# Eight indirect row transfers by GpSimd in place of one transfer by SyncE for the output weights of a two-layer transformer on eight cores

## The chip, the cores and the metric

The kernel runs on the 8 cores of one Trainium2 chip. Each core computes its share alone, and no data passes between cores. The metric is the device time of the slowest core, in microseconds (us).

## The reference, cut to what matters

Two transformer layers, each an attention and a feed-forward part with a layer norm ahead and a residual add behind, on an input of 2 batches x 1024 tokens x 256 channels, in float32.

```python
x = x + _L0_attn_ref(_layernorm(x), ...)   # relu linear attention, 8 heads of 32
x = x + _L0_ffn_ref(_layernorm(x), ...)    # two experts of 512, picked per token by argmax
x = x + _L1_attn_ref(_layernorm(x), ...)   # 16 heads, att is 128 x 128 over channels
x = x + _L1_ffn_ref(_layernorm(x), ...)    # ternary weights, 1024 hidden
...
def _L1_attn_ref(x, Wq, bq, Wk, bk, Wv, bv, Wo, bo):
    q = jnp.transpose((x @ Wq + bq).reshape(Bx, Tx, N_Q, N_HEADS), (0, 3, 2, 1))
    k = jnp.transpose((x @ Wk + bk).reshape(Bx, Tx, N_K, N_HEADS), (0, 3, 1, 2))
    v = jnp.transpose((x @ Wv + bv).reshape(Bx, Tx, N_V, N_HEADS), (0, 3, 2, 1))
    att = jax.nn.softmax(q @ k / math.sqrt(N_K), axis=-1)
    y = jnp.transpose(att @ v, (0, 2, 1, 3)).reshape(Bx, -1, N_V * N_HEADS)
    return y @ Wo + bo
```

`Wo` is 2048 x 256. It is used only in the third step, the attention of the second layer.

## The kernel before, in words

Every core works on one batch (four cores to a batch). It computes the first layer for all 1024 tokens of that batch, and of the second layer its own 4 heads and its own 256 tokens. Token `8 p + t` lies in partition `p`, tile `t`; there are TB = 8 tiles, worked on in PAIRS = 4 pairs. Matmul operands that need float32 accuracy are split in a high part (`_h`, rounded to the fp32r type, written by ScalarE) and a low part (`_l` = raw - high, a subtraction on VectorE or GpSimd), and TensorE adds the products high x high, high x low and low x high.

The order of each engine's work is written out by hand in four tables, PE_ORDER, ACT_ORDER, DVE_ORDER and POOL_ORDER. Each word is one stage, such as `T.1.2` (layer norm 1, pair 2: the transposes) or `H.1.3` (unit 1, quarter 3 of the hidden layer). An engine works strictly in its table's order and waits for semaphores ahead of instructions. SyncE (SP) issues the loads in the order of its own block. The stages that matter around the change:

- `S.k.p` (GpSimd, lines 489 to 501): 1/sqrt(variance) and the shift of layer norm k, pair p. `N.k.p` (lines 364 to 387) applies it and writes `xn`; on ScalarE for the pairs of norm 1. `T.k.p` turns `xn` with eight transposes on TensorE (L959), which ScalarE (L554, `xTh`) and VectorE (L706, `xTl`) bring to SBUF.
- `H.u.f` and `Y.u.q`: the two matmul stages of the experts (unit u is one expert on half of the tokens). H is evicted by ScalarE (L594, L595) and VectorE (`lH`, L359), and Y is added to `x` by VectorE (L793).
- `B.1.p` (GpSimd, L518): a bias row is added to pair p of `x`, after `xn` of that pair has been made. `mb.p` (VectorE, L783) waits for it.
- SyncE waits until the projection of layer 0 is complete (`pr_filled`, line 446), since the memory of `wo_raw` overlaps tiles of that stage, and then issues Wo (L447, 2 MB), the weights `k`, `q`, `v` (L430, 0.5 MB each) and `bvr` (L451).
- `W.wo3`, `W.wo0`, `W.wo1`, `W.wo2` (ScalarE, lines 528 to 531): each writes a quarter of `wo_h`. Each waits for `wo_in` >= 16, the whole of Wo.
- `wf` (GpSimd, `fold_wo`, lines 389 to 399) adds the eight tiles of Wo up in `scratch`, in four instructions at L394, L397 (two) and L399. TensorE's `ws` (L1100) multiplies the result with ones; it stands between `Y.1.0` and `fs` in PE_ORDER.
- `lW.wo0` and so on (L335) write the low parts of Wo, much later.

The places in the tables are these:

```python
PE_ORDER:   ... Y.0.0 H.1.1 H.1.2 H.1.3 T.1.2 T.1.3 Y.0.1 H.2.0 H.2.1 H.2.2 Y.1.0 ws fs H.2.3 ...
ACT_ORDER:  ... H.0.3 H.1.0 fa.3 W.wo3 N.1.2 N.1.3 T.1.2 T.1.3 H.1.1 H.1.2 H.1.3 W.wo0 W.k H.2.0 ...
DVE_ORDER:  ... lH.0.3 mk.0 mb.0 mk.1 Y.0.0 mb.1 T.1.2 T.1.3 lH.1.0 lH.1.1 ...
POOL_ORDER: ... lW.w1a.0 S.1.2 S.1.3 B.1.0 B.1.1 B.1.3 B.1.2 wf S.2.0 S.2.1 lW.wo0 ...
```

Of the kernel before, what the change touches and what calls it, by code (L numbers as in the profile page):

```python
# [70 lines left out]
"""  # L71
POOL_ORDER = """
S.0.0 S.0.1 B.0.1 S.0.2 lR.0.1 S.0.3 lW.w0a.1 lR.0.2 lR.0.3 B.0.2 bdiff B.0.0 B.0.3 lN.1 lN.2 lN.3 lW.w1b.0 S.1.0
S.1.1 lW.w0a.0 lW.w1b.1 lW.w0b.1 lW.w1a.0 S.1.2 S.1.3 B.1.0 B.1.1 B.1.3 B.1.2 wf S.2.0 S.2.1 lW.wo0 lW.k.1 lR.2.1
lW.k.0 lR.2.0 S.2.2 B.2.0 S.2.3 lW.wo1 lW.wo2 S.3.0 S.3.1 B.3.0
"""

# [27 lines left out]
def transformer(nc, x_in, wk, wq, wv, wproj, w0a, w0b, w1a, w1b, wo, qk, qq, qv, f1, f2, columns, rows, bv,  # L105
                out):
    with ExitStack() as ctx:
        def place(name, shape, dt, at):

            where = (at[0] + 31) // 32 * 32  # L110
            size = 4
            for n in shape[1:]:
                size *= n
            at[0] = where + size
            return nc.alloc_sbuf_tensor_at(name, shape, dt, offset=where)
# [8 lines left out]
        def sem(name):  # L124
            return ctx.enter_context(nc.semaphore(name))
# [100 lines left out]
        w_hi = {k: sem(f"weight_{k}_hi") for k in (*SPLIT, "wo")}  # L226
        w_lo = {k: sem(f"weight_{k}_lo") for k in (*SPLIT, "wo0", "wo1", "wo2", "wo3")}
        wo_in, f_in = sem("wo_loaded"), sem("ffn_loaded")
        half_set = sem("half_set")
        ones_set, row_ones = sem("ones_set"), sem("row_ones_set")  # L230
        dve_chain = sem("dve_chain")
        var_ready, rstd_ready, xn_ready = sem("var_ready"), sem("rstd_ready"), sem("xn_ready")
# [155 lines left out]

        def fold_wo(eng):

            eng.wait_ge(wo_in, 16)
            eng.wait_ge(f_abs, 4)
            w = raw["wo"]
            eng.tensor_tensor(fold, w[:, 0:2, :], w[:, 2:4, :], ALU.add).then_inc(folded, 1)  # L394
            for t in range(4, TB, 2):
                eng.wait_ge(folded, t // 2 - 1)
                eng.tensor_tensor(fold, fold, w[:, t:t + 2, :], ALU.add).then_inc(folded, 1)  # L397
            eng.wait_ge(folded, TB // 2 - 1)
            eng.tensor_tensor(fold[:, 0, :], fold[:, 0, :], fold[:, 1, :], ALU.add).then_inc(folded, 1)  # L399
# [27 lines left out]
        @block.sync  # L427
        def _(sp):
            def load(k, src):
                sp.dma_start(raw[k][:], src).then_inc(w_in[k], 16)  # L430

            load("wk", wk)
            sp.dma_start(x[:], x_in).then_inc(x_in_s, 16)
            load("wq", wq)
            sp.dma_start(cols[:], columns[:, P:]).then_inc(cols_in, 16)
            load("wv", wv)
            load("proj", wproj)
            load("w0a", w0a)
            sp.dma_start(rowc[:, 0:C], rows[0:C].partition_broadcast(P)).then_inc(bproj_in, 16)
            for k, src in (("w0b", w0b), ("w1a", w1a), ("w1b", w1b)):  # L440
                load(k, src)
            sp.dma_start(rowc[:, C:], rows[C:].partition_broadcast(P)).then_inc(rows_in, 16)
            sp.dma_start(f1raw[:], f1).then_inc(f_in, 16)
            sp.dma_start(f2raw[:], f2).then_inc(f_in, 16)

            sp.wait_ge(pr_filled, PAIRS)
            sp.dma_start(raw["wo"][:], wo).then_inc(wo_in, 16)  # L447
            for k, src in (("k", qk), ("q", qq), ("v", qv)):
                load(k, src)

# [8 lines left out]
        def _(pool):  # L459
# [62 lines left out]
        def _(act):  # L522
            act.wait_ge(ones_set, 1)
            for item in ACT_PLAN:
                kind, *at = item
                if kind == "W":
                    k, = at
                    if k[:-1] == "wo":
                        act.wait_ge(wo_in, 16)
                        ts = slice(2 * int(k[-1]), 2 * int(k[-1]) + 2)  # L530
                        nc.scalar.activation(wh["wo"][:, ts, :], raw["wo"][:, ts, :], ACT.Copy).then_inc(w_hi["wo"], 1)
                    elif k in centred:
                        act.wait_ge(centred[k], 1)
# [767 lines left out]
```

## Time and profile before

| | us |
|---|---|
| runs of the kernel before | 137.03 and 137.6, median 137.31 |
| span of the profiled execution (core 6, the slowest) | 134.9 |
| spans of the eight cores | 133.7 to 134.9 |
| median minus span | 2.4 |
| TensorE busy | 129.5 (96% of the span) |
| VectorE, ScalarE, GpSimd busy | 99.0, 77.4, 65.3 |

The profile is of one execution and shows it by its span, from the first to the last instruction; its whole device time is not listed beside the span, so the two runs stand for it, and the 2.4 us between are what lies ahead of the first and behind the last instruction. Times inside the profile are counted from the start of the span. In rows, PE is TensorE's matmuls, PEld its weight loads, DVE VectorE, ACT ScalarE, POOL GpSimd, SP or SPq SyncE, and L12 is line 12 of the kernel before. "Idle before <-X" names the work that ended an engine's wait. An issue row of a transfer shows the time that the issuing engine spent on it, while the time to landing runs from the issue until the semaphore says that all bytes are there.

### The profile page before, as it was taken

What the parts mean: (1) busy time and instruction counts of PE and PEld (TensorE: products, weight loads), DVE (VectorE), ACT (ScalarE), POOL (GpSimd) and SP (SyncE); (2) the same over time, 40 slices, a digit from 0 to 9 for tenths busy, and PEclk for the clock granted to TensorE, in tenths of its full rate; (3) what the DMA queues carried; (4) which work ended last, traced back from release to release, by engine and by line L of the source; (5) the groups of instructions that cost most, each with busy time, mean ns of one, the idle gap of its engine ahead of it and who ended that gap; (6) DMA issues with size and microseconds to landing.
All of it is one profiled execution on the core that took longest, in us unless ns stands there. A gap on an engine that the chain in (4) does not pass through costs nothing.

```text
span 134.9 us, 2471 instructions; the slowest of 8 cores (133.7 to 134.9 us)
## 1 busy us (share of the span) xinstructions
PE 129.5 (96%) x835; PEld 116.6 (86%) x835; DVE 99.0 (73%) x246; ACT 77.4 (57%) x147; POOL 65.3 (48%) x74
## 2 busy tenths in 40 slices
PE   6989999999999999999999999999999999998991
PEld 4769999998887989898979989999898888986990
DVE  2039999799875979655399998668398689986672
ACT  0075999985696499579913649905811047502720
POOL 4001278898679991399902079198980000015000
PEclk9999999999999999999999999999999999999999
DMA  4999999920003979600000000000000000000002
GB/s 121 240 300 260 291 348 265 325 92 5 0 2 78 287 278 291 239 1 0 0 5 0 2 0 0 5 0 0 0 0 0 5 0 0 0 0 5 5 0 78
DMA packets 3037, 11.91 MB, mean 88 GB/s; under 512 B 336, under 2 KB 848, under 8 KB 2384
## 3 DMA queue, kind: packets, MB, share of 16 engines
q1 hardware_dynamic: 3024, 11.74, 28.8%
q8 instruction: 7, 0.11, 0.3%
q14 instruction: 6, 0.05, 0.2%
HBM read 11.48 MB, written 0.26 MB: 87 GB/s over the span
## 4 chain that ended last, share of the span: by engine, by line
PE 79%; DVE 8%; DMA 6%; issue 2%; POOL 1%; ACT 1%; DVEq 0%; SPq 0%; ACTq 0%; POOLq 0%
PE ps L923 63%; PE ps L914 10%; DMA x<-in_x 6%; PE ps L959 3%; DVE den L747 1%; PE ps L1004 1%; DVE den L750 1%; DVE qk L407 1%; POOL rstd L492 1%; PE ps L938 1%; DVE stats L691 1%; DVE Q L416 1%; PE ps L1181 1%; PE ps L1100 1%; DVE rden L751 1%
## 5 line engine op out<-in xcount | busy, mean ns | idle before, releaser
L492 POOL TENSOR_TENSOR rstd<-mv,mhalf 128x2 f32<-128x2 f32 (+1 forms) x14 | 10.0, 713 | 43.5 <-DVE mv L697 43.5
L594 ACT ACTIVATE hh<-ps,cols 128x512 fp32r<-128x512 f32 x16 | 11.3, 707 | 10.1 <-PE ps L923 10.1
L518 POOL TENSOR_TENSOR x<-x,rowc 128x512 f32<-128x512 f32 x10 | 12.9, 1300 | 7.4 <-ACT xn L382 4.8
L691 DVE BATCH_NORM_STATS2 stats<-x 128x6 f32<-128x256 f32 x26 | 9.8, 416 | 7.1 <-DMA x<-in_x 6.8
L359 DVE TENSOR_TENSOR hl<-ps,hh 128x512 fp32r<-128x512 f32 x16 | 10.9, 688 | 5.3 <-ACT ps L595 5.0
L382 ACT ACTIVATE xn<-x,shift,rstd 128x256 f32<-128x256 f32 x14 | 7.6, 594 | 5.8 <-POOL shift L500 5.8
L595 ACT ACTIVATE ps<-ps,cols 128x512 f32<-128x512 f32 x16 | 10.9, 681 | 0.0
L554 ACT ACTIVATE xTh<-ps 128x512 fp32r<-128x512 f32 (+1 forms) x10 | 5.2, 558 | 8.4 <-PE ps L959 8.4
L938 PE MATMUL ps<-ones 128*128 128x512 f32 x25 | 8.5, 484 | 1.3 <-DVE ones L669 1.3
L706 DVE TENSOR_TENSOR xTl<-ps,xTh 128x512 fp32r<-128x512 f32 (+1 forms) x10 | 6.2, 632 | 3.6 <-ACT xTh L554 3.6
L793 DVE SCALAR_TENSOR_TENSOR x<-ps,mask,x 128x256 f32<-128x256 f32 x16 | 7.0, 477 | 2.5 <-PE ps L923 2.4
L923 PE MATMUL ps<-w0b_h,hh 128*128 128x256 f32 x32 | 8.2, 288 | 0.0
L348 POOL TENSOR_TENSOR xrl<-xn,xrh 128x512 fp32r<-128x512 f32 x5 | 6.0, 1203 | 4.5 <-ACT xrh L562 4.5
L923 PE MATMUL ps<-w1b_l,hh 128*128 128x256 f32 x32 | 8.0, 283 | 0.0
L923 PE MATMUL ps<-w1b_h,hh 128*128 128x256 f32 x32 | 8.0, 283 | 0.0
L923 PE MATMUL ps<-w0b_l,hh 128*128 128x256 f32 x32 | 8.0, 283 | 0.0
L335 POOL TENSOR_TENSOR wo_l<-wo_raw,wo_h 128x1024 fp32r<-128x1024 f32 x3 | 7.6, 2557 | 0.0
L914 PE MATMUL ps<-M,O 128*128 128x256 f32 x32 | 7.5, 382 | 0.1
L938 PEld LDWEIGHTS ps<-ones 128*128 128x128 f32 x25 | 5.5, 227 | 2.4 <-DVE ones L669 1.3
L914 PEld LDWEIGHTS ps<-M,O 128*128 128x128 f32 x32 | 5.8, 190 | 1.0 <-DVE M L739 0.3
L923 PE MATMUL ps<-wo_h,xrh 128*128 128x512 f32 x16 | 6.5, 404 | 0.0
L923 PE MATMUL ps<-wo_h,xrl 128*128 128x512 f32 x16 | 6.3, 395 | 0.0
(210 smaller groups left out, 416.9 us busy)
## 6 DMA issues: line engine op xcount, KB each, us to landing
wo_raw<-in_wo SPq DMA_DIRECT2D x1, 2048.0 KB, 10.0
x<-in_x SPq DMA_DIRECT2D x1, 1024.0 KB, 7.5
rowc<-in_rows SPq DMA_DIRECT2D x1, 1024.0 KB, 15.3
f1raw<-in_f SPq DMA_DIRECT2D x1, 1024.0 KB, 18.5
f2raw<-in_f SPq DMA_DIRECT2D x1, 1024.0 KB, 20.2
w0a_raw<-in_w0a SPq DMA_DIRECT2D x1, 512.0 KB, 9.0
w0b_raw<-in_w0b SPq DMA_DIRECT2D x1, 512.0 KB, 10.9
w1a_raw<-in_w1a SPq DMA_DIRECT2D x1, 512.0 KB, 12.6
```

Of the source, the lines that this page charges most:

```text
L335: eng.tensor_tensor(wl["wo"][:, ts, :], raw["wo"][:, ts, :], f32(wh["wo"][:, ts, :]), ALU.subtract).then_inc(w_lo[k], 1)
L359: eng.tensor_tensor(hl[u % 2][:, f, :], ps[:, 2 + i % HB, :], f32(hh[u % 2][:, f, :]), ALU.subtract).then_inc(h_lo[f], 1)
L382: last = eng.activation(xn[:, slot(k, p), i, :], x[:, t, :], ACT.Identity, bias=shift[:, n % 4, i:i + 1], scale=rstd[:, n % 4, i:i + 1])
L492: nc.gpsimd.tensor_tensor(rstd[:, n % 4, 0:w], mv[:, n % 4, 0:w, 1], mhalf[:, 0:w], ALU.pow).then_inc(rstd_ready, 1)
L518: nc.gpsimd.tensor_tensor(xs, xs, bias.to_broadcast([P, 2, C]), ALU.add).then_inc(biased, 1)
L594: nc.scalar.activation(hh[e][:, f, :], bank, func, bias=bias)
L595: nc.scalar.activation(bank, bank, func, bias=bias).then_inc(h_act, 1)
L691: last = nc.vector.bn_stats(stats[:, n % 8, i, 0:6], x[:, t, :])
L793: last = nc.vector.scalar_tensor_tensor(x[:, t + i, :], ps[:, q, i * C:(i + 1) * C], mask[:, t + i, u % 2:u % 2 + 1], x[:, t + i, :], ALU. ...
L914: last = mm(dst, a, b, start=(i == 0), stop=(i == len(terms) - 1))
L923: ins = mm(dst, a, b, start=first and i == 0, stop=last and i == len(terms) - 1)
L938: mm(ps[:, 1 if at[0] in (6, 7, 8) else 0, :], ones[:], ones[:].rearrange("p (a n) -> p a n", a=1).to_broadcast([P, 4, P]), start=True, st ...
```

## The change

SyncE no longer loads Wo. GpSimd makes a table of 128 x 8 row numbers at the start, column t of partition p holding 8 p + t, and after `S.1.3` it issues eight indirect transfers. Transfer t reads one number per partition and brings that row of Wo (seen as 1024 rows of 512 numbers, 2 KB) to tile t of `wo_raw`, 256 KB in all. Each transfer adds 16 to `wo_in`, so the readers wait for 128 instead of 16. The new stage is `gw` in POOL_ORDER. Nothing is changed in PE_ORDER, ACT_ORDER and DVE_ORDER.

```diff
@@ POOL_ORDER
-S.1.1 lW.w0a.0 lW.w1b.1 lW.w0b.1 lW.w1a.0 S.1.2 S.1.3 B.1.0 B.1.1 B.1.3 B.1.2 wf S.2.0 S.2.1 lW.wo0 lW.k.1 lR.2.1
+S.1.1 lW.w0a.0 lW.w1b.1 lW.w0b.1 lW.w1a.0 S.1.2 S.1.3 gw B.1.0 B.1.1 B.1.3 B.1.2 wf S.2.0 S.2.1 lW.wo0 lW.k.1 lR.2.1
@@ tiles
+        wo_rows = place("wo_rows", [P, TB], I32, top)
@@ fold_wo
-            eng.wait_ge(wo_in, 16)
+            eng.wait_ge(wo_in, 16 * TB)
@@ SyncE's block
             sp.wait_ge(pr_filled, PAIRS)
-            sp.dma_start(raw["wo"][:], wo).then_inc(wo_in, 16)
             for k, src in (("k", qk), ("q", qq), ("v", qv)):
                 load(k, src)
@@ GpSimd's block
+            nc.gpsimd.iota(wo_rows[:], [[1, TB]], base=0, channel_multiplier=TB).then_inc(rows_numbered, 1)
             pool.wait_ge(half_set, 1)
             for item in POOL_PLAN:
...
+                elif kind == "gw":
+
+                    pool.wait_ge(pr_filled, PAIRS)
+                    pool.wait_ge(rows_numbered, 1)
+                    for t in range(TB):
+                        nc.gpsimd.indirect_dma_start(
+                            raw["wo"][:, t, :], None, wo.rearrange("p t c -> (p t) c"),
+                            bass.IndirectOffsetOnAxis(ap=wo_rows[:, t:t + 1], axis=0)).then_inc(wo_in, 16)
@@ ScalarE's block, W.wo*
-                        act.wait_ge(wo_in, 16)
+                        act.wait_ge(wo_in, 16 * TB)
```

GpSimd before, from the end of `S.1.3` to the end of the fold (L495 and L500 are the shift of S.1.3, L518 the four B stages, L394 to L399 the fold):

```order
L495 TENSOR_SCALAR shift<-mv 128x2
L500 TENSOR_TENSOR shift<-shift,rstd 128x2 [waits nmean_ready,rstd_ready]
L518 TENSOR_TENSOR x<-x,rowc 128x512 [waits xn_ready,rows_loaded] x4
L394 TENSOR_TENSOR scratch<-wo_raw 128x1024 [waits f_abs,wo_loaded]
L397 TENSOR_TENSOR scratch<-scratch,wo_raw 128x1024 [waits wo_folded] x2
L399 TENSOR_TENSOR scratch<-scratch 128x512 [waits wo_folded]
```

GpSimd now, at the same place (L505 and L510 are the shift, L528 the four B stages, L396 to L401 the fold):

```order
L505 TENSOR_SCALAR shift<-mv 128x2
L510 TENSOR_TENSOR shift<-shift,rstd 128x2 [waits nmean_ready,rstd_ready]
L487 DMA wo_raw<-in_wo,wo_rows 128x512 [waits rows_numbered,proj_filled]
L487 DMA wo_raw<-in_wo,wo_rows 128x512 x7
L528 TENSOR_TENSOR x<-x,rowc 128x512 [waits xn_ready,rows_loaded] x4
L396 TENSOR_TENSOR scratch<-wo_raw 128x1024 [waits f_abs,wo_loaded]
L399 TENSOR_TENSOR scratch<-scratch,wo_raw 128x1024 [waits wo_folded] x2
L401 TENSOR_TENSOR scratch<-scratch 128x512 [waits wo_folded]
```

The eight issues stand ahead of the four B stages and of the fold, and everything behind them on GpSimd keeps its order.

SyncE before, its queue from the second layer's feed-forward weights on:

```order
L444 DMA f2raw<-in_f 128x2048
L447 DMA wo_raw<-in_wo 128x4096 [waits proj_filled]
L430 DMA k_raw<-in_qk 128x1024
L430 DMA q_raw<-in_qq 128x1024
L430 DMA v_raw<-in_qv 128x1024
L451 DMA bvr<-in_bv 128x512
```

SyncE now:

```order
L446 DMA f2raw<-in_f 128x2048
L432 DMA k_raw<-in_qk 128x1024 [waits proj_filled]
L432 DMA q_raw<-in_qq 128x1024
L432 DMA v_raw<-in_qv 128x1024
L452 DMA bvr<-in_bv 128x512
```

Wo has left this queue, and `k_raw` is the first after the wait for the projection.

## Rows read from the trace of the kernel before

**Rows 1.** The page: span, busy time by engine, TensorE's clock and DMA

```profile
span 134.9 us, 2471 instructions; the slowest of 8 cores (133.7 to 134.9 us)
PE 129.5 (96%) x835; PEld 116.6 (86%) x835; DVE 99.0 (73%) x246; ACT 77.4 (57%) x147; POOL 65.3 (48%) x74
PEclk9999999999999999999999999999999999999999
```

**Rows 2.** The chain that ended last: start us, us, what

```profile
43.12 14.47 PE ps L923 x84
57.59 0.87 PE ps L959 x8
58.46 9.94 PE ps L923 x66
68.40 0.86 PE ps L1100 x2
```

**Rows 3.** ScalarE's timeline: start us, us, instruction, idle before and what ended it

```profile
52.67 0.20 ACT L646 ACTIVATION_READ_ACCUMULATOR scratch<-f2raw 128x1 f32 x1
52.76 1.06 ACT L531 ACTIVATE wo_h<-wo_raw 128x1024 fp32r<-128x1024 f32 x1
53.71 2.26 ACT L382 ACTIVATE xn<-x,shift,rstd 128x256 f32<-128x256 f32 x4
58.06 1.09 ACT L554 ACTIVATE xTh<-ps 128x512 fp32r<-128x512 f32 x2 [2.08 <-PE ps L959]
...
63.40 1.10 ACT L537 ACTIVATE k_h<-k_raw 128x1024 fp32r<-128x1024 f32 x1
```

**Rows 4.** GpSimd's timeline, at the start and around the fold

```profile
9.98 0.73 POOL L492 TENSOR_TENSOR rstd<-mv,mhalf 128x2 f32<-128x2 f32 x1 [7.83 <-DVE mv L697]
...
48.73 2.54 POOL L518 TENSOR_TENSOR x<-x,rowc 128x512 f32<-128x512 f32 x2
56.12 2.60 POOL L518 TENSOR_TENSOR x<-x,rowc 128x512 f32<-128x512 f32 x2 [4.84 <-ACT xn L382]
58.68 2.41 POOL L394 TENSOR_TENSOR scratch<-wo_raw 128x1024 f32<-128x1024 f32 x1
61.16 4.90 POOL L397 TENSOR_TENSOR scratch<-scratch,wo_raw 128x1024 f32<-128x1024 f32 x2
66.14 1.30 POOL L399 TENSOR_TENSOR scratch<-scratch 128x512 f32<-128x512 f32 x1
```

**Rows 5.** TensorE's timeline around the transposes and ahead of `ws`

```profile
56.96 0.62 PE L923 MATMUL ps<-xTl,w1a_h 128*128 128x512 f32 x2
57.42 1.03 PE L959 MATMUL ps<-identity,xn 128*128 128x128 f32 x8
...
68.23 1.02 PE L1100 MATMUL ps<-scratch,onesf 128*128 128x512 f32 x2
```

**Rows 6.** DMA issues: KB each, us from issue to landing

```profile
wo_raw<-in_wo SPq DMA_DIRECT2D x1, 2048.0 KB, 10.0
...
v_raw<-in_qv SPq DMA_DIRECT2D x1, 512.0 KB, 14.0
wk_raw<-in_wk SPq DMA_DIRECT2D x1, 256.0 KB, 2.6
```

**Rows 7.** SyncE's issues, of those at line 430 and of Wo: min, median, max ns

```profile
L430 SPq DMA_DIRECT2D wk_raw<-in_wk x1: 373/373/373, 0.8 to 0.8; - x1
L447 SPq DMA_DIRECT2D wo_raw<-in_wo x1: 327/327/327, 41.8 to 41.8; - x1
```

**Rows 8.** Stretches of core 6, then core 1: busy, PEclk, DMA share, GB/s

```profile
48.00:56.00 8.00, 8.00 (x47) 7.00 (x46) 6.61 (x22) 7.73 (x14) 3.13 (x5) 1.00 0.93 305
...
42.00:48.00 6.00, 6.00 (x39) 5.25 (x38) 5.60 (x14) 3.84 (x8) 5.70 (x10) 1.00 0.96 356
44.00:48.00 4.00, 4.00 (x25) 3.50 (x24) 3.90 (x12) 3.16 (x6) 3.70 (x9) 1.00 0.96 407
```

**Rows 9.** VectorE's timeline: `mb.0`, `mb.1` and the low part of `T.1.2`, `T.1.3`

```profile
52.36 0.88 DVE L783 SCALAR_TENSOR_TENSOR x<-rowc,mask,x 128x256 f32<-128x256 f32 x2
...
55.44 0.88 DVE L783 SCALAR_TENSOR_TENSOR x<-rowc,mask,x 128x256 f32<-128x256 f32 x2 [0.20 <-DVE x L793]
58.76 1.29 DVE L706 TENSOR_TENSOR xTl<-ps,xTh 128x512 fp32r<-128x512 f32 x2 [2.44 <-ACT xTh L554]
```

**Rows 10.** The end of core 7: its last matmuls, then stretches with PEclk

```profile
131.02 0.64 PE L923 MATMUL ps<-f2t,gl 128*128 128x256 f32 x4
...
133.00:133.50 0.50, 0.00 (x0) 0.00 (x0) 0.00 (x0) 0.00 (x0) 0.00 (x0) 1.00 0.79 268
133.50:134.00 0.50, 0.00 (x0) 0.00 (x0) 0.00 (x0) 0.00 (x0) 0.00 (x0) 0.60 0.44 150
134.00:134.50 0.50, 0.00 (x0) 0.00 (x0) 0.00 (x0) 0.00 (x0) 0.00 (x0) 0.50 0.00 0
```

More of the change, by code:

```diff
@@ L10 @@
 F32R = mybir.dt.float32r
+I32 = mybir.dt.int32
 P = 128
@@ L228, in transformer @@
         wo_in, f_in = sem("wo_loaded"), sem("ffn_loaded")
-        half_set = sem("half_set")
+        half_set, rows_numbered = sem("half_set"), sem("rows_numbered")
         ones_set, row_ones = sem("ones_set"), sem("row_ones_set")
```

## The prediction

> **What bounds the kernel now.** I read the page first. TensorE is busy for 129.5 of 134.9 us, at full clock in every slice [rows 1]. The chain of waits agrees: from 43.12 us to the matmul of `ws` at 68.40 it is TensorE without a break [rows 2]. So the end moves by whatever time TensorE is made to wait, and nothing behind this stage is idle enough to give it back. What the change touches is off that chain, so the question is how near to it each reader of Wo stands.
>
> ScalarE is the nearest reader. Its timeline shows `W.wo3` starting at 52.76, right behind the work ahead of it, with no wait. Four `xn` instructions follow and end at 55.97. Then it is idle for 2.08 us until TensorE has made the transposes [rows 3]. TensorE reaches these at 57.42 and the second four, of `T.1.3`, at about 57.9 (half of the 0.87 us in the chain later) [rows 2, 5]. Wo may therefore be late by 57.9 - 55.97 = 1.9 us before TensorE waits for `xn`.
>
> GpSimd is the second reader and has less room. It waits 4.84 us for the `xn` of ScalarE, adds two biases from 56.12, and folds Wo until 66.14 + 1.30 = 67.44 [rows 4]. TensorE takes the fold up at 68.23 [rows 5]. If `xn` comes late, the fold comes late by as much, with 0.8 us of room, of which I count 0.1 for the passing of a semaphore: 0.7 us.
>
> **The change, part by part.** *SyncE's issue of Wo goes.* It took 0.33 us [rows 7]; `k`, `q`, `v` and `bvr` start that much earlier and have the queue for themselves. Of these `k_h` is first to be read, at 63.40, and ScalarE comes to it without waiting [rows 3]. So this is worth 0. It does mean that their 1.8 MB (at 305 GB/s 6 us) is in by about 48, and Wo meets an empty queue [rows 8].
>
> *The table of row numbers.* One small instruction of GpSimd in the first microseconds, where GpSimd then waits 7.83 us for the first variance [rows 4]. That wait hides anything up to several us: 0.
>
> *The start of Wo moves.* Before, Wo was issued at 41.8 and took 10.0 us, so it was there at 51.9, 0.9 us ahead of its first reader [rows 6, 7]. Now GpSimd first finishes `S.1.3`. What stood next in its queue started at 48.73 [rows 4], so the first issue comes 6.9 us later than before.
>
> *The eight issues.* No row of before shows GpSimd issuing a transfer. From below stands SyncE's 0.33 to 0.37 us for an issue [rows 7], eight of which are 2.6 to 3.0 us. From above I take GpSimd's work on a 128 x 1024 tile, 2.41 us [rows 4], eight of which are 19.3. GpSimd's plainest work on 128 rows lies between: 0.73 us for two numbers per row, and 1.3 us for 512 numbers per row (half of 2.60) [rows 4]. An issue must read 128 row numbers and make 128 reads and 128 writes, so I take the upper of these two as nearest, a little rounded down: 1.2 us, 9.6 us for eight. The last issue ends at 48.73 + 9.6 = 58.3.
>
> *The landing.* `wk_raw` has the same shape, 128 rows of 2 KB, and took 2.6 us from its issue to its landing on a nearly empty queue, 2.2 without its issue of 0.37 [rows 6, 7]. Eight times 256 KB in 9.6 us is 218 GB/s, under the 305 that this stretch carried [rows 8], so no backlog builds up. Wo is complete at 58.3 + 2.2 = 60.5. That is 7.8 us after 52.76, where ScalarE wants it.
>
> *What the late Wo does.* ScalarE waits from 52.76 to 60.5; its in-order queue holds the `xn` of pairs 2 and 3 behind `W.wo3`, though these need nothing of Wo. TensorE has matmuls of `H.1.3` until 57.58 [rows 5] and then waits. `T.1.3` starts 7.8 - 1.9 = 5.9 us late. On GpSimd the first two B stages follow the issues (58.3 to 60.9), and the other two wait for `xn` anyway, so they start at 56.12 + 7.8 = 63.9 and the fold ends at 75.2. TensorE, 5.9 us late, would be at `ws` by 74.1 and waits for the fold until 75.3. The loss has grown to 7.8 - 0.7 = 7.1 us. A reader who stops at ScalarE misses 1.2 us of it.
>
> *VectorE.* `mb.0` needs the first B stage, and waits from 52.36 to 48.73 + 9.6 + 1.3 = 59.6 instead. From `mb.0` to the end of `mb.1` it worked for 55.44 + 0.88 - 52.36 = 4.0 us [rows 9], so it is free at 63.6. The high part of `T.1.2` is not there before ScalarE has ended its `xn`, at 60.5 + 3.2 = 63.7, plus 0.6. So this delay costs 0, by a margin of under 1 us. If the landing were shorter than I take it, VectorE would be the next thing to come late.
>
> *TensorE's clock.* TensorE will be idle for about 5 us. On core 7 the granted clock was 1.00 at 133.4 and 0.50 (1.2 of 2.4 GHz) from 134.0 on, after last matmuls at 131.02 to 131.66: under 2.4 us of idleness went before the fall there, while on the slowest core it did not fall after as long [rows 1, 10]. No row shows a return, so the price is bounded by 0 and by a clock that stays low for all the work up to `ws`: 68.23 - 57.9 = 10.3 us of it would take 20.7. I take 4 us at the low level, in which half the work is done, so 2.0 us are lost. TensorE then reaches `ws` 5.9 + 2.0 = 7.9 us late, just behind the fold's 7.1, and the clock adds 0.8.
>
> Beside these rows stands the Trainium skill, TensorE: Matmul & The Clock Gate, section Why this matters for your kernels: it warns of idle gaps between bursts of matmuls, after which the engine is back at the half clock. By that rule the fall is near certain here, where core 7 and core 6 differ; if it does not come, the sum is 0.8 us less.
>
> **The sum.** 134.9 + 7.1 + 0.8 = 142.8 us of span. The same 7.9 us on the median of the runs, which is 2.4 above the span, give 137.3 + 7.9 = 145.2 us.
>
> **The rivals.**
>
> *Cheap issues, the bytes decide.* If an issue costs GpSimd about what it costs SyncE, the transfers queue up and the bytes set the landing. `wk_raw`'s 2.6 us hold 0.9 for its bytes at 305 GB/s, so 1.7 are fixed. 2.1 MB at 305 take 6.9 us, at the 356 of another core 5.9 [rows 6, 8]. Wo is then complete at 56.3 to 57.3, 3.6 to 4.6 us late, and the loss is 2.9 to 3.9 us: 140.7 us, slower by a little over 2%. For it speaks that SyncE issues 2 MB in 0.33 us; against it that eight lists of rows must be read and turned into addresses, on an engine that takes 0.7 us for the smallest of its other jobs here.
>
> This is the way in which the Trainium skill would have it (DMA: Bandwidth & Descriptors, Anatomy of one DMA, SWDGE path): a fixed 2 us per transfer that is mostly the wait for the last write, and little for making descriptors. By the page's fit one 2 MB transfer takes an estimated 6.8 us, so Wo at 55.5 and a loss of 2.1 us.
>
> *Not slower.* The same mechanism with fast bytes. If issues hide behind the bytes and the empty queue carries 407 GB/s, as core 1's did for 4 us [rows 8], Wo needs 1.7 + 5.2 us and is there at 55.6. It is 2.8 us late, of which 0.7 are covered ahead of the fold, so 2.1 are lost: 139.4 us, within 2%. It decides where Wo lands before 56.2, which allows a loss of 2.75 us. Against it: the slowest core counts, and none of core 6's stretches came near that rate.
>
> *Dear issues.* At 2.41 us each the last ends at 68.0, Wo lands at 70.2, and the loss is 17.4 - 0.7 = 16.7 us: 154 us. For it speaks that no GpSimd work on whole tiles here is fast; against it that an issue moves no tile.
>
> *A clock that stays low longer.* With 10 us at the low level 5 us of work are lost instead of 2.0, none of it behind the fold: 5.9 + 5.0 = 10.9 us, so 148.2 us. For it speaks that the stages behind the transposes are long runs of small matmuls; against it that every slice of the page is at full clock, the first one too [rows 1].
>
> **How the numbers follow.** The forecast, with issues of 0.8 to 1.7 us and a short low clock, gets 0.58 (its own range 141 to 150). Cheap issues at the usual rate get 0.14, not slower 0.06, dear issues 0.09, a long low clock 0.12; 0.01 is left for faster. About 2% is what a measurement of this kernel can tell from no change, here 2.7 us, so a time up to 140.1 is the same. Faster 0.01, same 0.07, slower 0.92. The range leaves out the dear issues and the lower half of the cheap ones: 140.6 to 151.0.
>
> **What would show it.** Right: eight issue rows on GpSimd from 48.7 on, of about 1.2 us each; ScalarE idle ahead of `wo_h` (now L541) for 7 to 8 us with the DMA of `wo_raw` as what ended it; TensorE idle 5 us ahead of the transposes and some 1 us ahead of `ws`, with the granted clock at 0.5 somewhere between; from `ws` to the end the same length as before, 134.9 - 68.2 = 66.7 us. Wrong: issue rows under 0.5 or over 2 us; a landing that runs on long after the last issue; an idle VectorE ahead of L716 that ends later than ScalarE's work; the clock at 1.00 throughout; a start of the first issue far from 48.7; or time that comes from behind `ws`.

## The result and the profile after

| | before | after |
|---|---|---|
| median of the runs, us | 137.31 | 147.25 (147.03 and 147.47) |
| ratio, 95% interval | | 1.071 (1.063 to 1.079) |
| span of the profiled execution | 134.9 (core 6) | 145.2 (core 0), with its device time 147.03 |
| spans of the eight cores | 133.7 to 134.9 | 143.3 to 145.2 |

The change costs 9.9 us of device time and 10.3 us of span. (The 145.2 of the table is a span, and only by chance the number that was forecast for the median of the runs.) All eight cores show the same picture: their `wo_h` waits 9.5 to 10.5 us for Wo, and their TensorE then 6.9 to 8.0 us ahead of the transposes. The rows below are of core 0. The page after, to be held against [rows 1]:

```profile
span 145.2 us, 2480 instructions; the slowest of 8 cores (143.3 to 145.2 us)
PE 132.1 (91%) x835; PEld 118.3 (81%) x835; DVE 100.0 (69%) x246; ACT 77.8 (54%) x147; POOL 73.2 (50%) x83
PEclk9999999999999999855799999999999999999999
```

GpSimd has nine instructions more (eight issues and the table) and 7.9 us more to do. The clock has a dent of four slices, from 58 to 73 us. TensorE is busy 2.6 us longer with the same 835 matmuls. GpSimd's timeline after, for [rows 4]:

```profile
49.36 1.21 POOL L487 DMA_INDIRECT wo_raw<-in_wo,wo_rows  x1 [0.67 <-issue]
50.88 0.95 POOL L487 DMA_INDIRECT wo_raw<-in_wo,wo_rows  x1 [0.30 <-issue]
...
58.41 0.95 POOL L487 DMA_INDIRECT wo_raw<-in_wo,wo_rows  x1 [0.30 <-issue]
59.38 2.49 POOL L528 TENSOR_TENSOR x<-x,rowc 128x512 f32<-128x512 f32 x2
66.19 2.51 POOL L528 TENSOR_TENSOR x<-x,rowc 128x512 f32<-128x512 f32 x2 [4.32 <-ACT xn L384]
68.66 2.38 POOL L396 TENSOR_TENSOR scratch<-wo_raw 128x1024 f32<-128x1024 f32 x1
...
76.10 1.30 POOL L401 TENSOR_TENSOR scratch<-scratch 128x512 f32<-128x512 f32 x1
```

An issue takes 0.95 us (the first 1.21), and 0.30 us more pass before the next: one every 1.25 us. The last ends at 59.36, and the fold at 77.40. ScalarE's timeline after, for [rows 3]:

```profile
62.83 1.06 ACT L541 ACTIVATE wo_h<-wo_raw 128x1024 fp32r<-128x1024 f32 x1 [10.19 <-DMA wo_raw<-in_wo,wo_rows]
63.79 2.25 ACT L384 ACTIVATE xn<-x,shift,rstd 128x256 f32<-128x256 f32 x4
```

Wo is complete at 62.8, 3.5 us after the last issue has ended, and the four `xn` stand behind it. On core 5 the trace has the time of each of the eight transfers from its issue to its landing:

```profile
DMA to landing us min/median/max: 3.6/4.4/4.8
```

It is 3.7 to 4.3 on core 4 and 3.8 to 4.7 on core 7. VectorE's timeline after, for [rows 9]:

```profile
60.75 1.80 DVE L793 SCALAR_TENSOR_TENSOR x<-rowc,mask,x 128x256 f32<-128x256 f32 x2 [8.65 <-issue]
...
64.76 0.88 DVE L793 SCALAR_TENSOR_TENSOR x<-rowc,mask,x 128x256 f32<-128x256 f32 x2 [0.20 <-DVE x L803]
66.83 0.69 DVE L716 TENSOR_TENSOR xTl<-ps,xTh 128x512 fp32r<-128x512 f32 x1 [1.20 <-ACT xTh L564]
```

VectorE is free at 65.64 and then waits 1.20 us for ScalarE, so it is not what TensorE waits for. But `mb.0` took 1.80 us where 0.88 is usual, beside GpSimd's L528. TensorE's timeline after, for [rows 5]:

```profile
56.75 0.62 PE L933 MATMUL ps<-xTl,w1a_h 128*128 128x512 f32 x2
65.01 2.26 PE L969 MATMUL ps<-identity,xn 128*128 128x128 f32 x8 [7.64 <-ACT xn L384]
...
78.63 1.02 PE L1110 MATMUL ps<-scratch,onesf 128*128 128x512 f32 x2
```

The chain that ended last after, for [rows 2], has no break between the transposes and `ws`:

```profile
66.19 1.09 PE ps L969 x4
67.28 11.51 PE ps L933 x66
78.79 0.86 PE ps L1110 x2
```

The same 66 matmuls took 9.94 us before. Windows of core 0 after (length, PE, PEld, DVE, ACT, POOL busy, PEclk, DMA share, GB/s):

```profile
59.00:60.00 1.00, 0.00 (x0) 0.00 (x0) 0.00 (x0) 0.00 (x0) 0.98 (x2) 1.00 0.68 139
60.00:61.00 1.00, 0.00 (x0) 0.00 (x0) 0.25 (x1) 0.00 (x0) 1.00 (x2) 0.74 1.11 164
61.00:65.00 4.00, 0.00 (x0) 0.02 (x1) 3.69 (x11) 2.09 (x4) 0.87 (x1) 0.50 0.15 54
65.00:69.00 4.00, 3.90 (x18) 3.54 (x19) 2.38 (x5) 3.33 (x7) 2.81 (x3) 0.50 0.00 0
69.00:70.00 1.00, 1.00 (x6) 1.00 (x6) 0.83 (x2) 1.00 (x3) 1.00 (x1) 0.50 0.00 0
70.00:71.00 1.00, 1.00 (x8) 1.00 (x7) 0.69 (x1) 1.00 (x3) 1.00 (x1) 0.64 0.00 0
71.00:72.00 1.00, 1.00 (x9) 0.94 (x8) 0.61 (x1) 1.00 (x2) 0.92 (x2) 1.00 0.00 0
52.00:61.00 9.00, 5.37 (x28) 4.23 (x27) 0.35 (x2) 0.64 (x2) 7.32 (x8) 0.97 0.79 189
```

TensorE's last matmul ended at 57.37. The clock fell between 60 and 61 to 0.50 (1.2 of 2.4 GHz), and came back between 70 and 71. The matmuls from 65.01 on ran at that level for 5.7 us. On the other seven cores too it fell to 0.50 in the wait and was back at 1.00 by 72.

The account of the 10.3 us: the second four transposes came 66.19 - 57.9 = 8.3 us late, `ws` 78.63 - 68.23 = 10.4. The second four need the last `xn`, which ends at 63.79 + 2.25 = 66.04, so the low clock adds nothing to their delay, and 8.3 are the wait for Wo. The other 2.1 are the clock. From `ws` to the end it is 66.6 us, as before.

### The profile page after: what moved, and what is told of

It reads as the page before. It is cut to its first block, busy times and chain, and to the rows that moved or that the text cites. A ratio compares the mean times of both kernels' runs of the same rounds, so it can differ in the third digit from the quotient of the medians.

```text
span 145.2 us, 2480 instructions; the slowest of 8 cores (143.3 to 145.2 us)
## 1 busy us (share of the span) xinstructions
PE 132.1 (91%) x835; PEld 118.3 (81%) x835; DVE 100.0 (69%) x246; ACT 77.8 (54%) x147; POOL 73.2 (50%) x83
## 4 chain that ended last, share of the span: by engine, by line
PE 51%; DVE 1%; issue 1%; POOL 0%; ACT 0%; DVEq 0%
PE ps L933 41%; PE ps L924 6%; PE ps L969 2%; PE ps L948 1%; PE ps L1191 1%; PE ps L1110 1%; POOL rstd L502 0%; ACT xn L384 0%; DVE stats L701 0%; PE ps L1210 0%; DVE x L882 0%; DVE x L914 0%; DVE xn L387 0%; DVEq L108 0%; DVE mv L707 0%
## 5 line engine op out<-in xcount | busy, mean ns | idle before, releaser
L604 ACT ACTIVATE hh<-ps,cols 128x512 fp32r<-128x512 f32 x16 | 11.1, 695 | 11.5 <-PE ps L933 11.2
L528 POOL TENSOR_TENSOR x<-x,rowc 128x512 f32<-128x512 f32 x10 | 12.7, 1286 | 6.9 <-ACT xn L384 4.3
L969 PE MATMUL ps<-identity,xn 128*128 128x128 f32 x20 | 4.2, 339 | 8.4 <-ACT xn L384 7.9
L969 PEld LDWEIGHTS ps<-identity,xn 128*128 128x128 f32 x20 | 2.8, 171 | 10.1 <-issue 10.0
L793 DVE SCALAR_TENSOR_TENSOR x<-rowc,mask,x 128x256 f32<-128x256 f32 x8 | 4.4, 595 | 8.9 <-issue 8.7
L541 ACT ACTIVATE wo_h<-wo_raw 128x1024 fp32r<-128x1024 f32 x4 | 4.3, 1066 | 10.2 <-DMA wo_raw<-in_wo,wo_rows 10.2
L933 PE MATMUL ps<-w0b_h,hh 128*128 128x256 f32 x32 | 9.4, 318 | 0.0
L487 POOL DMA_INDIRECT wo_raw<-in_wo,wo_rows x8 | 7.9, 982 | 2.8 <-issue 2.8
L933 PE MATMUL ps<-w0b_l,hh 128*128 128x256 f32 x32 | 9.0, 308 | 0.0
```

Of the source, the lines that this page charges most:

```text
L487: nc.gpsimd.indirect_dma_start(raw["wo"][:, t, :], None, wo.rearrange("p t c -> (p t) c"), bass.IndirectOffsetOnAxis(ap=wo_rows[:, t:t + 1 ...
L528: nc.gpsimd.tensor_tensor(xs, xs, bias.to_broadcast([P, 2, C]), ALU.add).then_inc(biased, 1)
L604: nc.scalar.activation(hh[e][:, f, :], bank, func, bias=bias)
L933: ins = mm(dst, a, b, start=first and i == 0, stop=last and i == len(terms) - 1)
L969: last = nc.tensor.transpose(ps[:, 6 + j % 2, (w * c + i) * P:(w * c + i + 1) * P], src[:, i, c * P:(c + 1) * P], ident)
```

## The experiments

Each ran beside the kernel before, whose median was 136.8 to 136.9. In several of them TensorE's granted clock went, on some or all cores, to a third level of 0.81 at 68 to 74 us and stayed there to the end. The time is that of the slowest core, and no data passes between the cores, so where only some cores were at 0.81, the spans of the others are told beside the time. Which cores stay free of it varies from one execution to the next, so such spans come from fewer than eight cores, and their highest is not quite the slowest of eight.

### The changed kernel again, and with other issues

`e9_after_again` is the changed kernel, unchanged.

> The changed kernel itself, beside the next three on one chip. In its profile TensorE's granted clock went 1.00, 0.50, 1.00 and stayed there; in the variants with fewer issues, with plain issues, with SyncE's late transfer and with warming matmuls it went to 0.81 at about 70 to 72 us and stayed there on most cores. Theory A: that level follows from the kernel (how TensorE pauses and resumes), and the changed kernel does not have it: 147.3 us again, ratio 1.07, all cores between 143 and 146 us at clocks of 0.96 to 0.98. Theory B: it follows from the chip or the day, and would show here too: 151 to 154 us, ratio 1.11 to 1.13, cores at 0.87 to 0.90.

147.18 us, ratio 1.074 (1.070 to 1.079), spans 142.9 to 145.1, clocks 0.96 to 0.98, no stretch at 0.81. It was on a third chip; the runs with 0.81 below were on two others. That the level is missing here is what theory A said, but a property of the chips is not excluded by it. The chip alone does not bring the level: `e2_idle_issues`, `e7_act_later` and `e8_hidden` ran on the same two and had none.

`e3_one_gather` brings Wo in by one indirect transfer with rows of 16 KB, `e5_four_gathers` by four with rows of 4 KB, and `e6_plain_eight` by eight plain transfers of GpSimd.

```diff
# e3_one_gather (cut: the row numbers are now 0 to 127, and the readers wait for 16)
...
-                    for t in range(TB):
+                    for t in range(1):
                         nc.gpsimd.indirect_dma_start(
-                            raw["wo"][:, t, :], None, wo.rearrange("p t c -> (p t) c"),
+                            raw["wo"][:, 8 * t:8 * t + 8, :].rearrange("p a c -> p (a c)"), None,
+                            wo.rearrange("p (t a) c -> (p t) (a c)", a=8),
...
# e6_plain_eight (cut: in place of the indirect transfer)
+                        nc.gpsimd.dma_start(raw["wo"][:, t, :], wo[:, t, :]).then_inc(wo_in, 16)
```

> The changed kernel with one indirect transfer of 128 rows of 16 KB in place of eight of 2 KB rows. If an issue costs by its 128 rows: one issue row of 1.2 us, GpSimd free at 50.6, the first B stages on time; the bytes then decide, 2.1 MB at 240 to 305 GB/s and 1.7 us fixed from 50.6 on, landing 59 to 61, loss 5.5 to 7.5 us with or without the clock, ratio 1.04 to 1.055. If the eight issues were all that kept Wo (the bytes hide): landing by 56, loss under 3 us, ratio under 1.02. If an issue costs by its bytes: an issue row of 8 us and the time of the changed kernel.

> The changed kernel with four indirect transfers of 128 rows of 4 KB. If an issue costs by its rows (1.25 us from start to start as in the changed kernel): last issue over at 54.4, 5 us earlier, and the bytes become the later of the two, landing 58 to 60, loss 5 to 7 us, ratio 1.035 to 1.05. If an issue costs by its bytes: 2.5 us each and the time of the changed kernel, 1.071.

> The changed kernel with eight plain transfers by GpSimd, of the same 128 x 2 KB, with no row numbers. If the price lies in reading row numbers: issues of well under 0.9 us, landing 2 us earlier or more, ratio 1.05 or less. If it lies in GpSimd making 128 reads and writes: issues of 0.9 to 1.25 us and a ratio of 1.06 to 1.07.

Measured: 153.6 us (ratio 1.121, 1.117 to 1.126), 153.8 (1.124, 1.117 to 1.130) and 153.5 (1.122, 1.116 to 1.127). All three forecasts of the time are missed, since none had the 0.81 level in it. In the profiled execution of e3 four cores had it, with spans of 147.5 to 151.7, and cores 2 to 5 had not, with 138.2 to 142.8; in one execution of e5 two cores without it ended at 142.7 and 142.9. In e6 every core had it, so its time without the level is not shown. The tile `wo_raw` in e3, core 7 (with 0.81 later on):

```profile
L542 ACT ACTIVATE wo_h<-wo_raw x4: 1046/1058/1111, 60.3 to 105.9; 128x1024 fp32r<-128x1024 f32 x4
L487 POOL DMA_INDIRECT wo_raw<-in_wo,wo_rows x1: 1216/1216/1216, 48.9 to 48.9; - x1
  ACT wo_h L542: 8.0, 1
DMA to landing us min/median/max: 11.3/11.3/11.3
```

GpSimd's timeline in e6, core 4:

```profile
48.89 4.60 POOL L487 DMA_DIRECT2D wo_raw<-in_wo  x8 [0.40 <-issue]
53.51 2.54 POOL L526 TENSOR_TENSOR x<-x,rowc 128x512 f32<-128x512 f32 x2
```

One issue costs 1.2 us, four end at 54.05 (e5, core 5), eight plain ones cost 4.6 us. Wo is nevertheless only there at 60.3, 60.7 and 60.3 on the slowest cores, and at 57.0 to 60.7, 58.5 to 60.9 and 59.1 to 60.3 over all cores, against 61.8 to 63.3 in the changed kernel. So with few or cheap issues the bytes set the landing: the 2 MB of e3 took 8.6 to 11.6 us. On the slowest cores the eight indirect issues cost 62.8 - 60.3 = 2.5 us of landing, and the cores of e3 without 0.81 end 2.4 us earlier (142.8 against 145.2). The rest of the loss is the late start and the bytes.

The four free cores of e3 also show the span following the landing: Wo there at 57.0, 57.5, 60.1 and 60.7 gives spans of 138.2, 138.8, 142.5 and 142.8, and 62.8 in the changed kernel gives 145.2.

`e1_sp_late` leaves GpSimd out: SyncE issues Wo in one transfer, but where GpSimd issues it now.

```diff
-            sp.dma_start(raw["wo"][:], wo).then_inc(wo_in, 16)
...
             sp.dma_start(bvr[:], bv[0].partition_broadcast(P)).then_inc(w_in["bv"], 16)
+            sp.wait_ge(shift_ready, shifts(norm(1, 3)) + 1)
+            sp.dma_start(raw["wo"][:], wo).then_inc(wo_in, 16)
```

> SyncE still brings Wo in with one transfer, but issues it behind k, q, v and bvr and only once the shift of S.1.3 is there, at about 48.8 us, where GpSimd now starts. GpSimd issues nothing. Theory A (the place of the issue in time costs, through ScalarE's queue and then the fold): Wo lands 7.5 to 8.6 us later, at 56.3 to 57.4, which is 3.6 to 4.7 us after 52.7; TensorE waits for xn by 2 to 3 us and 1 us more ahead of ws; loss 2.9 to 4.0 us, ratio 1.021 to 1.029. Theory B (the time that GpSimd spends on issuing costs, whoever brings Wo): no loss, ratio 1.00. If only eight row transfers are slow and one is fast from this place too, the loss is under 2 us.

Measured: 152.14 us (151.81 to 152.59), with 0.81 on most cores. On the twelve cores without it, in three of the four executions, the spans were 137.0 to 142.2. On core 6 Wo was issued at 48.4 and took 11.2 us, so it was there at 59.6, where it took 10.0 us from 41.8 before [rows 6, 7]; over all cores it was there at 56.4 to 59.6. Theory A has the mechanism, but both its landing (56.3 to 57.4) and its loss (2.9 to 4.0 us) were too small. The late start alone makes the cores without 0.81 some 2 to 7 us longer than the 135 of before. On the slowest of them 7 of the 10 us are there with no issue on GpSimd at all.

### The clock

`e4_kept_warm` puts 30 matmuls whose result nobody reads between `H.1.3` and `T.1.2`, and `e11_warm_through` 36 and four more between the transposes, so that TensorE has next to no pause.

```diff
# e4_kept_warm
-H.1.2 H.1.3 T.1.2 T.1.3 Y.0.1 ...
+H.1.2 H.1.3 heat.6 heat.6 heat.6 heat.6 heat.6 T.1.2 T.1.3 Y.0.1 ...
# e11_warm_through
+H.1.2 H.1.3 heat.6 heat.6 heat.6 heat.6 heat.6 heat.6 T.1.2 heat.7 T.1.3 Y.0.1 ...
```

> The changed kernel with 30 matmuls on a constant (some 6.5 us) between H.1.3 and T.1.2 on TensorE, in its wait for xn. Granted clock 1.00 throughout. T.1.3 starts at 66.2 as in the changed kernel and ws would be reached 10.3 us later, at 76.5, but the fold ends at 77.4: ws at 77.5 instead of 78.6, so the clock's net price is 1.1 us, ratio 1.063 against 1.071. If the fold binds nothing, the whole 2.1 us come back, ratio 1.056. If the clock costs nothing, 1.071.

> The changed kernel with 36 warming matmuls of 0.234 us between H.1.3 and T.1.2 and four between T.1.2 and T.1.3, so that TensorE has next to no idle time there (e4_kept_warm had 30 and 1.6 to 2.5 us of idle). Theory A: the 0.81 level comes when TensorE resumes on many cores after an idle stretch; without one it does not come: clock 1.00 to the end, all cores at 143 to 145.5 us, 146.5 us in all, ratio about 1.065; ws still waits for GpSimd's fold for 0.5 to 1.5 us. Theory B: it comes from something else (the warming matmuls' dense activity, or the later alignment of the cores), and stays: 0.81 from about 72 us, 152 us on those cores, 154 us, ratio 1.12 to 1.13.

e4: 154.28 us, ratio 1.127 (1.123 to 1.132), and 160.8 in one of five executions. On seven cores the clock never fell to 0.50 in the wait (on core 6 it did, from 66 to 70 us), but from about 72 us it was at 0.81 on six cores (151.0 to 152.3); cores 6 and 7 ended at 144.4 and 143.2. e11: 146.27 us, ratio 1.066 (1.062 to 1.071), all cores 143.2 to 144.7, clock 1.00. TensorE's timeline in e4, core 7:

```profile
56.65 7.01 PE L948 MATMUL ps<-ones 128*128 128x512 f32 x30
64.16 0.63 PE L969 MATMUL ps<-identity,xn 128*128 128x128 f32 x4 [0.50 <-ACT xn L384]
...
76.62 1.12 PE L1110 MATMUL ps<-scratch,onesf 128*128 128x512 f32 x2 [0.72 <-POOL scratch L401]
```

With the clock up, `ws` waits for the fold (0.72 us here, 0.52 in e11). The clock's fall costs 2.1 us of TensorE, but only 147.18 - 146.27 = 0.9 us of the end, e9 and e11 being of one chip. The forecast for e4 (ratio 1.063) is missed for the 0.81; e11's (146.5 us) is met. That e11 has no 0.81 and e4 has it would speak for the pause as its cause; the two were on different chips, so it is not shown.

### VectorE beside GpSimd

`e7_act_later` takes `W.wo3` out of `xn`'s way, to behind `H.1.3` in ACT_ORDER. `e2_idle_issues` is the kernel before, Wo by SyncE, with eight indirect transfers of 64-byte rows that nobody reads in GpSimd's place `gw`.

```diff
# e7_act_later
-... fa.3 W.wo3 N.1.2 N.1.3 T.1.2 T.1.3 H.1.1 H.1.2 H.1.3 W.wo0 ...
+... fa.3 N.1.2 N.1.3 T.1.2 T.1.3 H.1.1 H.1.2 H.1.3 W.wo3 W.wo0 ...
# e2_idle_issues (cut)
+                    for t in range(TB):
+                        nc.gpsimd.indirect_dma_start(
+                            spare[:, t, :], None, wo.rearrange("p t (g c) -> (p t g) c", c=16),
...
```

> The changed kernel with W.wo3 moved behind H.1.3 in ScalarE's order, so that xn does not wait for Wo. Theory A+B (two paths of nearly the same length): TensorE makes the transposes on time, but the low part of T.1.3 comes at 66 since mb.0 waits for the first B stage until 60.6, and the fold ends at 73.2; TensorE waits 4 us inside H.2.0 and about 1 us ahead of ws; loss 5.1 us, or up to 6 if the clock falls, ratio 1.037 to 1.045. Theory A alone (ScalarE's queue is all): ratio 1.00 to 1.01.

> Wo comes by SyncE at 41.8 us as in the kernel before. GpSimd issues eight indirect transfers of 128 rows at the changed kernel's place, but of 64 bytes per row into a spare tile that nobody reads. Theory B (GpSimd's time for issuing has a path of its own): issues take 10.7 us as in the changed kernel, mb.0 on VectorE waits until 60.6, the low part of T.1.3 comes at 66 instead of 60, TensorE waits some 4 us inside H.2.0 and 1 us ahead of ws, since the fold ends at 73.2; loss 5.1 us, ratio 1.037. Theory A alone (only a late Wo costs): wo_h starts at 52.7 and nothing is lost, ratio 1.00.

Both were slower than the changed kernel: 155.42 us (ratio 1.134, 1.129 to 1.139) and 155.35 (1.135, 1.131 to 1.138), with no 0.81 in either. Neither forecast had that (losses of 5 to 6 us at most were expected). VectorE's timeline in e2, core 0:

```profile
61.04 8.64 DVE L796 SCALAR_TENSOR_TENSOR x<-rowc,mask,x 128x256 f32<-128x256 f32 x2 [8.66 <-issue]
69.72 2.45 DVE L780 SCALAR_TENSOR_TENSOR gated<-xn,rowc 128x256 f32<-128x256 f32 x1
```

GpSimd's timeline there:

```profile
58.67 0.95 POOL L490 DMA_INDIRECT spare<-in_wo,wo_rows  x1 [0.30 <-issue]
59.64 4.97 POOL L531 TENSOR_TENSOR x<-x,rowc 128x512 f32<-128x512 f32 x4
64.57 2.33 POOL L397 TENSOR_TENSOR scratch<-wo_raw 128x1024 f32<-128x1024 f32 x1
66.98 4.90 POOL L400 TENSOR_TENSOR scratch<-scratch,wo_raw 128x1024 f32<-128x1024 f32 x2
71.96 1.32 POOL L402 TENSOR_TENSOR scratch<-scratch 128x512 f32<-128x512 f32 x1
```

Two instructions of VectorE, 0.88 us before [rows 9], last 8.64 us while GpSimd's adds stand back to back, and the next one 2.45 instead of 0.41; e7 has the same 8.64 and 2.45. TensorE waits 15.9 us for `hl` behind them (16.0 in e7), and in that wait its clock is at 0.50. Before, and after the change, `xn` kept GpSimd idle in the middle (4.84 and 4.32 us), and VectorE got through there. With `xn` on time and the B stages late, that gap is gone. `e10_pause` tests it: e2 with the gap put back, by a wait of GpSimd.

```diff
                     pool.wait_ge(xn_ready, norm(k, OWN - 1 if k == 3 else p) + 1)
+                    if (k, p) == (1, 3):
+                        pool.wait_ge(xT_lo, turned(("T", 1, 2)))
```

> The kernel before with the eight small gathers that nobody reads (as in e2_idle_issues), and GpSimd's order unchanged, but GpSimd waits ahead of B.1.3 until VectorE has written xTl of pair 2. So GpSimd does the same work later. Theory A: in e2_idle_issues VectorE's instructions on two SBUF operands did not get through while GpSimd's adds stood back to back (two L796 took 8.64 us), and that was what cost most. Then here mb.0 takes under 2 us and starts at 61, xTl is written at about 66, TensorE resumes at about 67.5 to 68.5 in place of 77.9, and the cores whose granted clock has no stretch at 0.81 have spans of 143 to 145 us where e2 had 153. Theory B: VectorE is slow there from the issues or their descriptors, not from the adds: mb.0 stays at 4 us or more and the span at 150 or more; the later fold makes it worse, not better. If a stretch at 0.81 comes in, it adds 7 to 8 us under either, and then the unaffected cores and the rows decide.

146.35 us, ratio 1.068 (1.063 to 1.072), all cores 143.2 to 144.5, no 0.81. VectorE's timeline in e10, core 4:

```profile
60.82 1.81 DVE L798 SCALAR_TENSOR_TENSOR x<-rowc,mask,x 128x256 f32<-128x256 f32 x2 [8.67 <-issue]
62.66 0.42 DVE L782 SCALAR_TENSOR_TENSOR gated<-xn,rowc 128x256 f32<-128x256 f32 x1
```

GpSimd does the same work later, and the kernel is 9 us faster than e2. The issues are the same in both, so they are not what held VectorE up (theory B). Theory A holds in its numbers: `mb.0` 1.81 us from 60.82, and `xTl` from 65.73. The Trainium skill, SBUF — State Buffer, section Who interferes with whom, has a rule for it: a VectorE instruction with two inputs in SBUF contends with a GpSimd instruction that reads SBUF, as the two engines share a pair of ports under an exclusive lock. The traces agree that VectorE is kept out, and show it kept out beyond a single instruction: its two took 8.64 us, 4.3 each, where the longest of GpSimd's takes 2.45.

### Wo out of everyone's way

`e8_hidden` leaves the eight issues and moves what stood around them: `B.1.0` and `B.1.1` ahead of `gw`, both `W.wo` behind `H.2.2`, `ws` behind `Y.1.1`.

```diff
@@ POOL_ORDER
-... S.1.3 gw B.1.0 B.1.1 B.1.3 ...
+... S.1.3 B.1.0 B.1.1 gw B.1.3 ...
@@ ACT_ORDER
-... fa.3 W.wo3 N.1.2 ...
+... fa.3 N.1.2 ...
-... H.1.3 W.wo0 W.k H.2.0 H.2.1 H.2.2 H.2.3 ...
+... H.1.3 W.k H.2.0 H.2.1 H.2.2 W.wo3 W.wo0 H.2.3 ...
@@ PE_ORDER
-... Y.1.0 ws fs H.2.3 H.3.0 Y.1.1 Y.2.0 ...
+... Y.1.0 fs H.2.3 H.3.0 Y.1.1 ws Y.2.0 ...
```

> The changed kernel with each reader moved out of the way: B.1.0 and B.1.1 ahead of the eight issues, W.wo3 and W.wo0 behind H.2.2 on ScalarE, and ws behind Y.1.1 on TensorE. Issues from 51.9 to 62, Wo there at 65.4, fold over at 74.5, ws wanted at 75. If the loss was only in who waited, nothing is left of it: ratio 1.00 (0.995 to 1.01), no wait of TensorE over 0.5 us between 42 and 80. If the software-made transfers slow something else (ports, queues), a remainder over 1 us stays.

141.03 us, ratio 1.029 (1.025 to 1.033), spans 136.5 to 139.4. So with the readers moved, a Wo that lands later than in the changed kernel costs 4 us instead of 10. Neither ScalarE nor TensorE waits for Wo any more, though it came only at 65.6 (core 2); but the forecast of no loss is missed, since the fold from 65.62 to 74.48 met VectorE's `mk.2`. VectorE's timeline in e8, core 2:

```profile
68.89 1.91 DVE L777 SCALAR_TENSOR_TENSOR gated<-xn,rowc 128x256 f32<-128x256 f32 x1
...
70.74 2.61 DVE L777 SCALAR_TENSOR_TENSOR gated<-xn,rowc 128x256 f32<-128x256 f32 x1
```

TensorE then waited 2.1 us for `hl` and 0.7 for the fold. `e12_split_fold` starts from e8, takes one gather of 16 KB rows, and cuts the fold in two, so that `mk.2` and `mb.2` have GpSimd idle beside them.

```diff
@@ POOL_ORDER
-... B.1.3 B.1.2 wf S.2.0 S.2.1 ...
+... B.1.3 B.1.2 wf S.2.0 wf2 S.2.1 ...
@@ PE_ORDER
-... Y.1.1 ws Y.2.0 H.3.1 ...
+... Y.1.1 Y.2.0 ws H.3.1 ...
@@ DVE_ORDER
-... Y.1.1 ft.0 S.2.1 mk.3 lH.3.0 Y.2.0 lH.3.1 ...
+... Y.1.1 S.2.1 mk.3 lH.3.0 Y.2.0 ft.0 lH.3.1 ...
```

> The order of e8_hidden with one gather of 128 rows of 16 KB in place of eight of 2 KB rows, and GpSimd's fold cut in two: the first two adds ahead of S.2.0, the last two behind it, so that they leave VectorE's mk.2 and mb.2 alone; ws behind Y.2.0 on TensorE and ft.0 behind Y.2.0 on VectorE. Theory A: what e8_hidden still lost (4 us) was VectorE held up by the fold (its L777 took 1.91 and 2.61 us where 0.41 is usual) and TensorE waiting for it: here those rows are at 0.4 to 0.5, TensorE does not wait between 60 and 80 us, and the time is that of the kernel before within 1%: 136.5 to 138 us, ratio 0.995 to 1.01. Theory B: a Wo that comes after 60 us costs in itself, or the later ws and ft.0 cost: ratio 1.02 to 1.03, 140 to 141 us.

140.44 us, ratio 1.025 (1.021 to 1.029), spans 137.4 to 138.6: theory A's number is missed, and the time is that of theory B. Theory A's row for `mk.2` came true, 0.42 us. VectorE's timeline in e12, core 5:

```profile
68.93 0.42 DVE L781 SCALAR_TENSOR_TENSOR gated<-xn,rowc 128x256 f32<-128x256 f32 x1
...
73.32 3.49 DVE L387 TENSOR_SCALAR xn<-x,mv,rstd 128x256 f32<-128x256 f32 x2
```

The second half of the fold (72.93 to 76.67) now lay beside L387, which took 3.49 us where 0.73 is usual. `hl` came late behind it, TensorE waited 2.3 us, and its clock was 0.70 on average from 80 to 84 us. I had moved the collision, not removed it. Whether a late Wo or the later `ws` and `ft.0` cost something besides (theory B) is not separated from this. No version here beats the kernel before.

## Why the prediction was right, and where its sizes were off

The forecast of 145.2 us was 2.1 us short of 147.25, inside the range and on the right side. The path is the forecast one, and the shortfall is that of the landing; in two places below, a step held by luck. Step by step:

- **What bounds the kernel.** As said: TensorE's chain has no break ahead of the transposes, and `ws` to the end is 66.6 us (66.7 said).
- **The start and the issues.** The first issue row stands at 49.36, not 48.73: 0.67 us pass on GpSimd ahead of it. The period is 1.25 us, against 1.2. The last issue ended 1.1 us later than said (59.36 against 58.3).
- **The landing.** This is the term that was mis-sized most: 3.5 us after the last issue, not 2.2, which with the 1.1 of the issues makes Wo 2.3 us later than said, as much as the span is longer than said (145.2 against 142.8). The step took `wk_raw` on a nearly empty queue as its measure, 2.6 us with its issue; here a transfer took 3.6 to 4.8 us, so even the fastest took 1.0 more. From 52 to 61 the DMA engines had a mean share of 0.79 for 189 GB/s, where in [rows 8] 0.93 carried 305: each byte kept them busy longer, so they were nearer to full than "no backlog builds up" assumed. Why, the runs do not tell. e3 and e1 say the same from the other side: 2 MB took 8.6 to 11.6 and 8.2 to 11.2 us. The 6.8 us that were estimated beside the rival of cheap issues from the Trainium skill, DMA: Bandwidth & Descriptors, section Anatomy of one DMA, are under all of these.
- **ScalarE.** `wo_h` at 62.8 instead of 60.5, a wait of 10.2 instead of 7.8. The in-order queue, with `xn` behind it, and the 1.9 us of room were right: 62.83 - 52.76 - 1.9 = 8.2, measured 8.3.
- **The fold.** The prediction said two things here: its sum has TensorE come to `ws` 0.8 us behind the fold, and its list of signs has TensorE wait some 1 us ahead of `ws`. The sum was right and the sign missed. It ended at 77.40, as late as Wo (10.0 us), but TensorE came to `ws` only at 78.63, since both its own wait and the clock had delayed it by more. The sum had the larger of the two delays, so nothing was lost by it. With the clock kept up, e4 and e11 show the wait, of 0.5 to 0.7 us.
- **VectorE.** Costs nothing, as said, with 1.2 us of margin. The reason it held is not one I gave, and that is luck: GpSimd happened to be idle while VectorE caught up. With that idle time gone (e7, e2), `mb.0` alone takes 7.8 us more, and TensorE waits 16 us.
- **The clock.** 2.1 us lost at the low level against 2.0, and 0.9 us of the end against 0.8. The level, the fall and the return came, but the closeness is partly luck: the low level lasted 5.7 us of matmuls and not 4, and 1.2 of these lay ahead of 66.19, where the second four transposes wait for `xn` anyway; of the 4.5 left less than half was lost. The rule of the Trainium skill, TensorE: Matmul & The Clock Gate, section Why this matters for your kernels, by which the fall is near certain, agrees with the traces: all eight cores fell to 0.50.

Of the rivals, cheap issues are refuted for this change (0.95 us, and not SyncE's 0.33). But its other half, that the bytes decide where issues are cheap, is true of e3 and e6, with a landing on their slowest cores 3 to 4 us later than it was given. Dear issues and a long low clock did not come. "Not slower" needed Wo by 56.2, and it came at 62.8.

What stays open is the level of 0.81. It came in e1, e3, e4, e5 and e6, and not in the kernel before, the changed kernel, e2, e7, e8, e10, e11 and e12. Between cores of one execution with nearly the same landing of Wo it cost 8 to 9 us (e3, e4). The times of e3, e5 and e6 say nothing on their own of what fewer or cheaper issues are worth.

## What to carry to other kernels

A transfer's late landing is priced at its first in-order reader and at everything queued behind that reader, then again at the next engine; here 10 us of lateness became 8 on TensorE. A shorter issue helps little (2.4 of the 10 us here) where the transfer starts 7 us later and the bytes take 11: what must move is the start or the readers. Before an engine's wait is taken away, look at what ran in it: GpSimd's idle gap was what let VectorE's SBUF instructions through, and filling or shifting it cost more than the wait itself.

## What the runs showed of the hardware that was not expected

- GpSimd's indirect issue costs 0.95 us plus 0.30 between two, for 128 row numbers, with rows of 64 bytes (e2), 2 KB and 4 KB alike. A plain issue of 256 KB on GpSimd costs 4.60 / 8 = 0.58 us, SyncE's 0.33.
- VectorE's instructions on SBUF operands were held up while GpSimd's adds ran back to back, beyond the length of a single add: 8.64 us for 0.88 and then 2.45 for 0.41 (e2, e7), 1.91 and 2.61 for 0.41 (e8), 3.49 for 0.73 (e12, with only one tile as input). Its instructions with an operand in PSUM were not: `hl` took 0.69 us beside the fold in the changed kernel.
- The granted clock has a level of 0.81 that sets in at 68 to 74 us, in these runs always some us after a pause of TensorE (which also passed without it, in the changed kernel, e2, e7 and e10), in cores 0 and 1, 2 and 3, 4 and 5 or 6 and 7 together, and holds to the end. Windows of e3, core 7, and the same of its core 3, which stayed free of it:

```profile
64.00:68.00 4.00, 4.00 (x21) 4.00 (x20) 2.91 (x5) 3.42 (x7) 4.00 (x3) 0.50 0.00 0
72.00:76.00 4.00, 4.00 (x26) 3.69 (x25) 2.17 (x4) 2.48 (x4) 2.71 (x2) 0.81 0.00 0
100.00:130.00 30.00, 30.00 (x163) 26.97 (x163) 21.02 (x51) 10.24 (x24) 10.05 (x10) 0.81 0.00 1
```

```profile
72.00:76.00 4.00, 4.00 (x20) 3.08 (x19) 3.79 (x16) 1.24 (x2) 0.04 (x1) 1.00 0.01 4
100.00:130.00 30.00, 29.55 (x171) 25.57 (x170) 24.25 (x59) 9.50 (x25) 6.58 (x5) 1.00 0.00 1
```
